# Masks on GpSimd, smaller weight loads, one context accumulator and a new order of steps in an eight-core transformer layer

## The chip, the cores and the metric

The kernel runs on the 8 cores of one Trainium2 chip. Every core works alone on its half of one of the four sequences: the program is the same on all of them, and nothing is exchanged between cores. The metric is the time on the device of the slowest core, in microseconds; it is given as a median of runs. A core has a tensor engine (PE, with its weight loads PEld), a vector engine (DVE), a scalar engine (ACT), GpSimd (POOL) and a sync engine (SP), each with its own queue of instructions that it works off in order, and semaphores tie them together. Loads and stores run on 16 DMA engines; here SP issues nearly all of them, and POOL issues those that cast from float32 to bfloat16.

## What is computed

One transformer layer on x of shape (4, 4096, 1024): attention with 16 heads of 64 between two layernorms, then a feed-forward network with ternary weights between two layernorms, both with a residual.

```python
def _bitlinear(x, w):
    return jnp.einsum('bsi,oi->bso', _act_quant(x), _weight_quant(w))
# _act_quant: scale = 127 / max|x| of the row, round, clip
# _weight_quant: scale = 1 / mean|w|, round to -1, 0, 1

qkv = jnp.einsum('bsh,hf->bsf', layernorm(x), wqkv)
q, k = rope(q), rope(k)
logits = jnp.einsum('bqhd,bkhd->bhqk', q / 8, k)
probs = softmax(logits + causal)
ctx = jnp.einsum('bhqk,bkhd->bqhd', probs, v)
x = x + layernorm(jnp.einsum('bsf,fh->bsh', ctx, wo))
h = silu(bitlinear(layernorm(x), w_gate)) * bitlinear(layernorm(x), w_up)
x = x + layernorm(bitlinear(h, w_down))
```

The mean of |w| runs over a whole weight matrix of 4 million numbers, so every core reads each of the three matrices twice: once for the mean, once to make the ternary weights.

## The kernel before

A core makes keys and values for all 4096 tokens of its sequence (32 tiles of 128) and queries, attention and feed-forward for its own 2048 (16 tiles). The program is built as five lists of instructions, one per engine, in the order in which the Python code emits them: `V`, `A`, `G`, `T` and `P.dma` append to the lists of DVE, ACT, POOL, PE and an issuing engine, with the waits named in `dep`. So the order of the code is the order within every engine. `V` and `G` also put a drain in front of the instruction, unless `dr=False`. All instructions of a matmul helper have one line, L140.

The projection stage. POOL issues the casting loads of `wk`, `wv` and `wq` (24 of them) with some memsets in between; SP loads the first three tiles of x. `build_tables` makes the sine and cosine tables on DVE and ACT. Then a loop over tiles: `ln` (statistics on DVE, three small instructions on POOL, normalising on ACT), `k_unit`, `trk_unit` (transposes of the roped k, and its store), `v_unit`, `trx` (transposes of the normalised tile into `xnT`), and for every other tile `trq_unit` and `q_unit`. `rope_mul` takes two multiplies on DVE (L363, L368) and an add on POOL (L373). Meanwhile ACT sums the absolute values of w_gate and w_up, in blocks of 2 MB (`wst`, L295). The layernorm runs one tile ahead.

The attention stage. It has 640 steps: 8 pairs of heads, in each 4 runs of 512 queries, in a run 8, 16, 24 or 32 blocks of 128 keys; the last eight blocks of each run lie on the diagonal and are masked. A step is `qk` (logits of two heads), `ex` (the exponential on ACT, L660, and on the diagonal the mask multiply, L670, on DVE) and `pv` (product with the values, summed in `cp`). `qk` is emitted two steps ahead. At the end of a run `finish` copies `cp` to `cs` on DVE (L698); four steps later the sums of the row are inverted, sent out to memory (`rcps`) and back as a broadcast (`rbc`), and twelve steps later they are multiplied in (L719, L722) and the result is stored. There are two `cp`. The generator `w_units` gives DVE a piece of the weight work in each step that isn't on the diagonal: 32 sums of |w_down| (L576), the means, and for each of the three matrices 32 pairs of a compare (`wneg`, L607) and a combine into 8-bit weights (L615). Its loads (`wf`) are 1 MB in two buffers. The load of wo, cast by POOL, is issued as the stage begins.

The feed-forward stage. After a fence of everything, a loop over 16 tiles (`t`) emits, in this order: `quant(t-1)` (DVE), `gu(t, 0)`, `gu_post(t, 0)`, `gu(t, 1)`, `trh(t-1, 0)`, `gu_post(t, 1)`, `lna(t+1)`, and so on to `gu(t, 7)`, with four `down(t-1, k)` between them, and at the end `wo_unit(t+2)` and `trxq(t+1)`. `gu` is 8 matmuls for the gate and 8 for up, `gu_post` multiplies them on DVE and takes the largest value; a `gu(t, n)` waits for the product of `gu_post(t, n-2)`. `wo_unit` is the output projection of a tile into `wps2`, `lna` its layernorm and residual, `lnb` the next layernorm and the 8-bit rounding, `trxq` the transposes of the rounded tile. `wps2` is used by `wo_unit` and by `down` in turn. The context is loaded by groups of four tiles (`ctxg`, 1 MB).

Of the kernel before, what the change touches and what calls it, by code (L numbers as in the profile page):

```python
# [13 lines left out]
ALU = mybir.AluOpType  # L14
# [80 lines left out]
def build_nc():  # L95
# [47 lines left out]
    sb = sbuf(es)  # L143
# [4 lines left out]
    acc = sb("acc", [128, 32], F32)  # L148
# [5 lines left out]
    esK = ExitStack()  # L154

    def sbk(name, shape, dt):
        return esK.enter_context(nc.sbuf_tensor(name, shape, dt,
                                                side="right"))

    kbuf = [sbk("kbuf%d" % i, [128, S], BF16) for i in range(2)]  # L160
    vbuf = [sbk("vbuf%d" % i, [128, NKB * 130], BF16) for i in range(2)]
    qbuf = [sbk("qbuf%d" % i, [128, NT], BF16) for i in range(2)]

    l_id = P.dma("sync", "lC0", idn[:], idn_h.ap())
    l_ih = P.dma("sync", "lC1", idh[:], idh_h.ap())
    l_mk = P.dma("sync", "lC2", maskd[:], mask_h.ap())
# [3 lines left out]
    sba = sbuf(esA)  # L170
# [4 lines left out]
    xin = [sba("xin%d" % i, [128, 1024], F32) for i in range(3)]  # L175
    xn = [sba("xn%d" % i, [128, 1024], BF16) for i in range(2)]
# [6 lines left out]
    vst = [sba("vst%d" % i, [128, 8 * 260], BF16) for i in range(2)]  # L183
# [4 lines left out]
    wst = [sba("wst%d" % i, [128, 4096], F32) for i in range(2)]  # L188
# [25 lines left out]

    G(lambda e: e.memset(mhalf[:], -0.5), dr=False)
    G(lambda e: e.memset(onesf[:], 1.0), dr=False)
    for i in range(32):
        g_frq = G(lambda e, i=i: e.memset(
            frq[:, i:i + 1], float(10000.0 ** (-2.0 * i / 64.0))), dr=False)
    wk_ld = load_w(wk, 1024, "lWK")  # L220
    for b in range(2):
        g_ones = G(lambda e, b=b: e.memset(
            bass.AP(vst[b], 64, [[8 * 260, 128], [65, 32]]), 1.0), dr=False)
    wv_ld = load_w(wv, 2048, "lWV")
    wq_ld = load_w(wq, 0, "lWQ")

    def build_tables():
        ang = wst[0][:, 0:1024]
        kk = wst[0][:, 1024:2048]
        rr = wst[0][:, 2048:3072]  # L230
        V(lambda e: e.tensor_tensor(
            bass.AP(wst[0], 0, [[4096, 128], [32, 32], [1, 32]]),
# [4 lines left out]
        for which in range(2):  # L237
# [16 lines left out]
            else:  # L254
# [4 lines left out]
                    bass.AP(wst[0], 2048, [[4096, 128], [32, 32], [1, 32]]),  # L259
# [3 lines left out]
                    bass.AP(wst[0], 2048, [[4096, 128], [32, 32], [1, 32]]),  # L263
# [5 lines left out]
    tab = build_tables()  # L269


    wblocks = [(h, c, which) for which, h in enumerate((wg_h, wu_h))
               for c in range(8)]
    w_use = {0: tab[1], 1: None}
    w_idx = {"i": 0}

    def wsrc(which, c):
        if which < 2:
            h = (wg_h, wu_h)[which]
            return h.ap()[c * 128:(c + 1) * 128, :]  # L280
# [72 lines left out]
    rope = {"n": 0}  # L353
    add_t = {}
# [3 lines left out]
    def rope_mul(ps, t, tok, kb_):  # L358
# [7 lines left out]
            ALU.mult), dep=[tok, add_t.get(n - 2)] + tab, dr=False)  # L366
# [39 lines left out]
    def v_unit(t):  # L406
        i, j = t // 2, t % 2
        tok = proj(t, vps, wv, [wv_ld, v_ev.get(t - 1)])
        if t % 2:
            proj_t[t] = tok  # L410
        v_ev[t] = A(lambda e: e.activation(
            bass.AP(vst[i % 2], j * 130, [[8 * 260, 128], [260, 8], [65, 2],
# [65 lines left out]
    w_ld[0] = wsum_load(0)  # L478
    w_ld[1] = wsum_load(1)
    NW = len(wblocks)  # L480
    ln(0)
    trx(0)
    load_x(3)
    for t in range(1, NKB + 2):
        if t < NKB:
            ln(t)
            if t + 3 < NKB:
                load_x(t + 3)
        if t - 1 < NKB:
            k_unit(t - 1)  # L490
        if 0 <= t - 2 < NKB:
            trk_unit(t - 2)
        if t - 1 < NKB:
            v_unit(t - 1)
        if t < NKB:
            trx(t)
        if 0 <= t - 2 and (t - 2) % 2 == 0:
            trq_unit(t - 2)
        if t - 1 < NKB and (t - 1) % 2 == 0:
            q_unit(t - 1)  # L500
        if t % 2 == 0:
            i = w_idx["i"]
# [653 lines left out]
```

How the kernel before makes its waits and increments, by code:

```python
    def wait(self, eng, dep):  # L48
        for d in dep:
            if not d:
                continue
            sn, val = d
            if val <= 0 or self.waited[eng].get(sn, 0) >= val:
                continue
            self.waited[eng][sn] = val
            h = self.sem[sn][0]
            self.q[eng].append(lambda e, h=h, v=val: e.wait_ge(h, v))
# [1 line left out]
    def emit(self, eng, fn, dep=(), inc=True, dr=None):  # L59
        self.wait(eng, dep)
        if dr is None:
            dr = eng in ("vector", "gpsimd")
        if dr:
            self.q[eng].append(lambda e: e.drain())
        if not inc:
            self.q[eng].append(fn)
            return None
        sn = self.OWN[eng]
        h = self.sem[sn][0]
        self.sem[sn][1] += 1
        self.q[eng].append(lambda e, fn=fn, h=h: fn(e).then_inc(h, 1))
        return (sn, self.sem[sn][1])
# [1 line left out]
    def dma(self, eng, lane, dst, src, dep=()):  # L74
        self.lane(lane)
        self.wait(eng, dep)
        h = self.sem[lane][0]
        self.sem[lane][1] += 16
        self.q[eng].append(
            lambda e, h=h: e.dma_start(dst, src).then_inc(h, 16))
        return (lane, self.sem[lane][1])
```

## Time and profile before

| what | value |
|---|---|
| median of 3 runs | 2158.15 us (2155.5 to 2163.07) |
| the profiled execution | 2162.54 us |
| its span on the slowest core (core 5) | 2160.9 us |
| spans of the eight cores | 2141.4 to 2160.9 us |
| mean granted PE clock, core 5 | 0.897 of full speed |
| busy share PE, DVE, ACT, POOL | 79%, 49%, 39%, 10% |
| projection, to the first logits | 0 to 421.8 us |
| attention, to the last copy of cp | 421.8 to 1230.9 us |
| feed-forward, to the end | 1230.9 to 2160.9 us |

The page's first part gives the busy time of each engine, its second part the same in 40 slices with the clock that PE was granted (1.00 is 2.4 GHz, 0.50 is 1.2 GHz) and the DMA's share, its fifth the costliest groups of instructions. Idle time of an engine counts only where another waits for it, so the stages are read one by one, and in each the wait that ends last. The times below are on the span's own clock.

### The profile page before, as it was taken

To read this page: it belongs to the slowest core of one execution; us is meant where nothing else is said; L and a number is where in the kernel's file an instruction comes from. 1 tells how busy PE (TensorE), PEld (TensorE's weight loads), DVE (VectorE), ACT (ScalarE), POOL (GpSimd) and SP (SyncE) were. 2 spreads that over 40 slices of the span, in tenths; PEclk is the share of its full clock that TensorE was granted. 3 is DMA by queue.
4 is the path that set the end of the run, shared out by engine and by line. 5 is a ranking of instruction groups with operands and counts; after the bars stand their busy time and mean duration, and the time that the engine had idled before them with its cause. 6 is when DMAs were issued, how large, how long until landed. Compare 5 with 4: busy or idle time off the path is not lost.

```text
span 2160.9 us, 26191 instructions; the slowest of 8 cores (2141.4 to 2160.9 us)
## 1 busy us (share of the span) xinstructions
PE 1703.2 (79%) x8450; PEld 702.7 (33%) x8450; DVE 1057.4 (49%) x1697; ACT 833.3 (39%) x950; POOL 214.1 (10%) x369
## 2 busy tenths in 40 slices
PE   0799999735667676668989758999997999799996
PEld 0344444311112121212222224444443444344443
DVE  2466666435566666654232235444444555344543
ACT  0243434334566565658978711111121121121211
POOL 2244444200000000000000000000000000000000
PEclk9999999866678877879989988999999999999998
DMA  9599999765444453542020020000001000100000
GB/s 201 111 196 216 217 211 223 138 179 201 174 138 179 138 181 128 174 139 89 18 72 28 16 71 1 20 20 20 20 20 40 20 20 20 40 20 20 20 10 20
DMA packets 96933, 203.69 MB, mean 94 GB/s; under 512 B 14624, under 2 KB 64416, under 8 KB 88864
## 3 DMA queue, kind: packets, MB, share of 16 engines
q1 hardware_dynamic: 92304, 193.63, 32.4%
q0 software_dynamic: 4496, 8.39, 2.6%
q8 instruction: 71, 1.16, 0.2%
q14 instruction: 62, 0.51, 0.1%
HBM read 176.44 MB, written 33.82 MB: 97 GB/s over the span
## 4 chain that ended last, share of the span: by engine, by line
PE 54%; DMA 14%; DVE 10%; DVEq 7%; ACT 5%; issue 4%; POOLq 4%; POOL 1%; SPq 1%; ACTq 0%
PE wps L140 14%; PE gps L140 9%; PE ups L140 8%; PE cp L140 7%; DVEq L64 7%; DMA wf<-wdt 5%; PE lp L140 4%; POOLq L64 4%; DMA rcps<-rs 4%; PE kps L140 3%; ACT pt L660 3%; PE vps L140 3%; PE qps L140 3%; DVE wneg L607 2%; DMA wf<-wut 2%
## 5 line engine op out<-in xcount | busy, mean ns | idle before, releaser
L660 ACT ACTIVATE pt<-lp 128x1024 bf16<-128x1024 f32 (+3 forms) x640 | 528.4, 943 | 277.6 <-PE lp L140 274.3
L140 PE MATMUL cp<-pt,vbuf 128*65 128x512 bf16 (+3 forms) x1280 | 398.2, 397 | 202.1 <-DVE pt L670 199.7
L140 PE MATMUL wps<-wd,hqT 128*128 128x512 fp8e4 x1024 | 258.9, 411 | 44.2 <-ACT yb L848 42.6
L140 PE MATMUL lp<-qbuf,kbuf 64*128 64x512 bf16 (+3 forms) x1280 | 249.0, 381 | 22.6 <-ACT pt L660 12.2
L140 PE MATMUL gps<-wg,xqT 128*128 128x512 fp8e4 x1024 | 246.5, 384 | 25.6 <-DVE xqT L896 17.8
L928 ACT ACTIVATE sil<-gps,sc 128x512 f32<-128x512 f32 x128 | 86.0, 686 | 429.3 <-PE gps L140 410.5
L140 PE MATMUL ups<-wu,xqT 128*128 128x512 fp8e4 x1024 | 242.0, 379 | 0.0
L140 PEld LDWEIGHTS cp<-pt,vbuf 128*65 128x65 bf16 x1280 | 96.4, 117 | 347.2 <-issue 339.7
L140 PEld LDWEIGHTS lp<-qbuf,kbuf 64*128 64x128 bf16 x1280 | 72.8, 94 | 288.6 <-issue 286.7
L670 DVE TENSOR_TENSOR pt<-pt,maskd 128x256 bf16<-128x256 bf16 x256 | 74.7, 292 | 184.5 <-ACT pt L660 173.8
L140 PEld LDWEIGHTS wps<-wd,hqT 128*128 128x128 bf16 x1024 | 104.4, 104 | 177.0 <-issue 83.4
L935 DVE TENSOR_TENSOR hb<-ups,sil 128x512 f32<-128x512 f32 x128 | 87.7, 685 | 132.5 <-PE ups L140 127.0
L140 PEld LDWEIGHTS gps<-wg,xqT 128*128 128x128 bf16 x1024 | 99.2, 99 | 144.8 <-issue 33.8
L140 PEld LDWEIGHTS ups<-wu,xqT 128*128 128x128 bf16 x1024 | 100.4, 98 | 121.6 <-issue 1.5
L140 PE MATMUL kps<-wk,xnT 128*128 128x512 bf16 x512 | 119.3, 387 | 9.7 <-DVE xnT L338 9.7
L373 POOL TENSOR_TENSOR ktm<-ra,rb 128x1024 bf16<-128x1024 f32 x48 | 113.1, 2356 | 134.3 <-DVE rb L368 132.0
L325 ACT ACTIVATE xn<-xin,st 128x1024 bf16<-128x1024 f32 x32 | 39.7, 1241 | 212.4 <-POOL st L309 212.4
L842 POOL TENSOR_SCALAR sc<-sc 128x1 f32<-128x1 f32 x16 | 3.0, 190 | 1162.9 <-DVE sc L838 1162.9
L140 PE MATMUL vps<-wv,xnT 128*128 128x512 bf16 x512 | 115.7, 379 | 0.0
L140 PE MATMUL wps<-woS,ctxg 128*128 128x512 bf16 x256 | 65.0, 412 | 40.7 <-DMA ctxg<-ctx 35.8
L607 DVE TENSOR_SCALAR wneg<-wf,wthr 128x1024 bf16<-128x1024 f32 x96 | 72.2, 753 | 49.4 <-DMA wf<-wdt 18.6
L938 DVE TENSOR_REDUCE sc<-hb 128x1 f32<-128x512 f32 x128 | 87.8, 686 | 12.4 <-issue 0.9
(110 smaller groups left out, 1432.6 us busy)
## 6 DMA issues: line engine op xcount, KB each, us to landing
wf<-wdt SPq DMA_DIRECT2D x32, 1024.0 KB, 6.0
xin<-xkv SPq DMA_DIRECT2D x32, 512.0 KB, 11.7
wst<-wgt SPq DMA_DIRECT2D x8, 2048.0 KB, 17.3
wst<-wut SPq DMA_DIRECT2D x8, 2048.0 KB, 17.7
wf<-wgt SPq DMA_DIRECT2D x16, 1024.0 KB, 5.6
wf<-wut SPq DMA_DIRECT2D x16, 1024.0 KB, 5.5
vv<-vst SPq DMA_DIRECT2D x16, 520.0 KB, 13.4
kt<-kst SPq DMA_DIRECT2D x16, 512.0 KB, 15.6
```

The lines of the kernel that those rows point to most:

```text
L64: self.q[eng].append(lambda e: e.drain())
L140: return T(lambda e: e.matmul(out, lhsT, rhs, start=start, stop=stop), dep, inc)
L325: xn_t[t] = A(lambda e: e.activation(xn[t % 2][:], x[:], AF.Identity, bias=stc(sl, 16), scale=stc(sl, 15)), dep=[g, trx_t.get(t - 2)])
L373: add_t[n] = G(lambda e: e.tensor_tensor(ktm[kb_][:], ra[b][:], rb[b][:], ALU.add), dep=[v, trk_t.get(kb_)])
L607: V(lambda e, b=b, which=which, z=z: e.tensor_scalar(wneg[z][:], wf[b][:, z * 1024:(z + 1) * 1024], wthr[:, 4 + which:5 + which], 1.0, ALU ...
L660: exp_t[j] = A(lambda e: e.activation(bass.AP(pt[j % 3], 0, [[1024, 128], [512, 2], [1, n]]), bass.AP(lp[j % 2], 0, [[1024, 128], [512, 2] ...
L670: ready[j] = V(lambda e: e.tensor_tensor(ap, ap, mk, ALU.mult), dep=[exp_t[j], l_mk])
L842: G(lambda e: e.tensor_scalar(scc(t, 14), scc(t, 13), 1.0, EPS, ALU.mult, ALU.add), dep=[v])
L928: sil_t[(t, n)] = A(lambda e: e.activation(sil[b][:], gps[b][:], AF.Silu, scale=scc(t, 42)), dep=[tg, prev])
L935: gum[(t, n)] = V(lambda e: e.tensor_tensor(hb[:, n * 512:(n + 1) * 512], ups[b][:], sil[b][:], ALU.mult), dep=[tok, sil_t[(t, n)]], dr=False)
L938: V(lambda e: e.tensor_reduce(scc(t, 44 + n), hb[:, n * 512:(n + 1) * 512], axis=AX, op=ALU.max, apply_absolute_value=True))
```

## The change

Nine things are edited together.

1. Every SBUF tensor is given an address by hand; the tensors of the later stages reuse those of earlier ones.
2. First loads: four tiles of x before the small constants; `wk` before POOL's memsets. The blocks for the absolute sums are 1 MB, cover w_gate alone and begin at tile 3; `build_tables` is emitted after `ln(0)`, `ln(1)` and `trx(0)`.
3. The layernorm runs two tiles ahead (four `xin`, three `xn`), and `trx(t+1)` stands right behind `k_unit(t)`.
4. V is stored by four tiles instead of two. Both pairs of heads that come first are loaded by quarters during the projection.
5. The mask multiply moves from DVE to POOL; `pt` has four buffers instead of three.
6. There is one `cp`, and two `cs` instead of three. Multiplying in the inverse sums comes 20 steps after the run's end instead of 12.
7. Weight loads are 512 KB in five buffers. DVE takes the absolute sums of w_up as well as w_down (64 pieces of 1024 columns), the sums have no drain in front, and a piece is emitted in every step.
8. The load of wo is issued at step 100 instead of at the start of the stage. `wps2` is allocated through attention, and two `wo_unit` with their `lna` are emitted inside the last run of attention; the context is loaded by groups of two tiles, one group further ahead.
9. In the feed-forward loop `gu(t, 0)` comes before `quant(t-1)`, `lna(t+1)` right behind `quant(t-1)`, `lnb(t+1)` behind `gu_post(t, 3)`, and `trxq(t+1)` before `gu(t, 7)`.

The core of the diff:

```diff
-    for t in range(3):
+    for t in range(4):
         load_x(t)
...
-    tab = build_tables()
...
         if j == 3:
             st_v[i] = P.dma(
...
     ln(0)
+    ln(1)
     trx(0)
-    load_x(3)
-    for t in range(1, NKB + 2):
+    tabs["t"] = build_tables()
+    w_use[0] = w_use[1] = tabs["t"][1]
+    for t in range(NKB + 1):
+        if t + 2 < NKB:
+            ln(t + 2)
+        if 1 <= t and t + 3 < NKB:
+            load_x(t + 3)
         if t < NKB:
...
+            k_unit(t)
+        if t + 1 < NKB:
+            trx(t + 1)
+        if t >= 1:
+            trk_unit(t - 1)
         if t < NKB:
...
+            v_unit(t)
+        if t % 2 == 1:
+            trq_unit(t - 1)
+        if t < NKB and t % 2 == 0:
+            q_unit(t)
+        if t == 3:
+            wsum_load(0)
+            wsum_load(1)
+        if t >= 5 and t % 3 != 0:
+            wsum_step()
...
-    wo_ld = P.dma("gpsimd", "lWO",
...
+        units = [("s", w, c, z) for w in (1, 2) for c in range(8)
+                 for z in range(4)]
+        units += [("q", w, c, z) for w in range(3) for c in range(8)
+                  for z in range(4)]
...
+        def neg(k, which):
+            V(lambda e: e.tensor_scalar(
+                wneg[k % 2][:], wf[k % NWF][:], wthr[:, 4 + which:5 + which],
+                1.0, ALU.is_ge, ALU.subtract), dep=[ld[k]])
+
+        def tern(k, which, col):
+            free[k] = V(lambda e: e.scalar_tensor_tensor(
+                w8[which][:, col:col + 1024], wf[k % NWF][:],
+                wthr[:, which:which + 1], wneg[k % 2][:],
+                ALU.is_gt, ALU.add, saturate=False))
...
-            ready[j] = V(lambda e: e.tensor_tensor(ap, ap, mk, ALU.mult),
+            ready[j] = G(lambda e: e.tensor_tensor(ap, ap, mk, ALU.mult),
                          dep=[exp_t[j], l_mk])
...
-            dep = dep + [cp_free[r % 2]]
+            dep = dep + [cp_free["v"]]
...
-        delayed.append((j + 12, part3))
+        delayed.append((j + 20, part3))
...
+    early = {4: lambda: (load_cg(0), load_cg(1), load_xr(0), load_xr(1)),
+             10: lambda: wo_unit(0), 11: lambda: lna(0),
+             16: lambda: wo_unit(1), 17: lambda: lna(1)}
...
+        if j == 100:
+            wo_ld = P.dma(
+                "gpsimd", "lWO",
+                bass.AP(woS, 0, [[8 * 1024, 128], [1024, 8], [1, 1024]]),
+                wo_h.ap().rearrange("(a p) f -> p a f", p=128))
+        wstep()
+        if hp == 7 and s == 3 and kb in early:
+            early[kb]()
...
     for t in range(NOWN + 1):
         gt = t < NOWN
...
+        if gt:
+            gu(t, 0)
         if pr:
             quant(t - 1)
+        if nx and t >= 1:
+            lna(t + 1)
         if gt:
-            gu(t, 0)
             gu_post(t, 0)
             gu(t, 1)
+            gu_post(t, 1)
         if pr:
             trh(t - 1, 0)
         if gt:
-            gu_post(t, 1)
-            if t + 1 < NOWN:
-                lna(t + 1)
...
             gu(t, 6)
             gu_post(t, 6)
+            if nx:
+                trxq(t + 1)
             gu(t, 7)
             gu_post(t, 7)
             if t + 2 < NOWN:
                 load_xr(t + 2)
...
                 wo_unit(t + 2)
-            if t + 1 < NOWN:
-                trxq(t + 1)
```

## Rows read from the trace of the kernel before

**Rows 1.** Windows: span, busy (instructions) PE, PEld, DVE, ACT, POOL; PEclk, DMA share, GB/s.
```profile
92.41:391.70 299.29, 279.20 (x1680) 140.56 (x1681) 188.70 (x239) 112.35 (x85) 127.01 (x126) 0.99 1.03 214
421.80:986.20 564.40, 361.17 (x1534) 103.19 (x1535) 334.69 (x472) 318.74 (x385) 0.94 (x1) 0.76 0.49 161
1315.80:2080.30 764.50, 690.02 (x3457) 321.83 (x3458) 374.69 (x687) 147.82 (x182) 45.83 (x140) 0.95 0.07 22
```
**Rows 2.** Start: chain (start, us), DMA queue of 0 to 75 us, timeline rows.
```profile
23.13 41.12 POOLq L64
...
q1 hardware_dynamic: 1448, 6.47, 28.4%
...
5.70 1.23 DVE L231 TENSOR_TENSOR wst<-pos,frq 128x1024 f32<-128x1024 f32 x1 [5.70 <-DMA pos<-poscol]
...
21.45 1.06 ACT L252 ACTIVATE cosT<-wst 128x1024 f32<-128x1024 f32 x1 [6.05 <-DVE wst L250]
...
68.50 0.69 DVE L338 COPY xnT<-tpx 128x1024 bf16<-128x1024 bf16 x1 [45.47 <-PE tpx L332]
```
**Rows 3.** Timeline of PE in one projection pair: start, us, what [idle before <-releaser].
```profile
305.08 0.61 PE L332 MATMUL tpx<-idn,xn 128*128 128x128 bf16 x8 [0.82 <-ACT xn L325]
...
306.69 3.61 PE L140 MATMUL kps<-wk,xnT 128*128 128x512 bf16 x16 [0.53 <-DVE xnT L338]
```
**Rows 4.** Waits in attention (420 to 1243): us in total, times, longest.
```profile
PE cp L140 <- DVE pt L670: 199.7, 34, 34.7
```
**Rows 5.** Groups by form: busy us, mean ns; the last by line, min/median/max.
```profile
L607 DVE TENSOR_SCALAR wneg<-wf,wthr 128x1024 bf16<-128x1024 f32 x96 | 72.2, 753 | 49.4 <-DMA wf<-wdt 18.6 <-DMA wf<-wgt 11.6 <-DMA wf<-wut 10.8
L615 DVE SCALAR_TENSOR_TENSOR wu<-wf,wthr,wneg 128x1024 fp8e4<-128x1024 f32 x32 | 41.1, 1284 | 3.0
L576 DVE TENSOR_REDUCE acc<-wf 128x1 f32<-128x1024 f32 x16 | 19.5, 1220 | 51.8 <-DMA wf<-wdt 51.2
L670 DVE TENSOR_TENSOR pt<-pt,maskd 128x256 bf16<-128x256 bf16 x256 | 74.7, 292 | 184.5 <-ACT pt L660 173.8 <-issue 1.0
...
L373 POOL TENSOR_TENSOR ktm<-ra,rb x48: 2348/2357/2362, 77.7 to 409.4; 128x1024 bf16<-128x1024 f32 x48
```
**Rows 6.** A window in attention with loads alone; the DMA issue of wo.
```profile
505.00:510.00 5.00, 0.00 (x0) 0.00 (x0) 2.35 (x4) 0.00 (x0) 0.00 (x0) 0.50 1.01 387
...
woS<-wo POOLq DMA_DIRECT2D x1, 2048.0 KB, 35.2
```
**Rows 7.** Timeline: copies at the ends of head pairs 6 and 7.
```profile
1158.06 1.22 DVE L698 COPY cs<-cp 65x1024 f32<-65x1024 f32 x1 [1.03 <-PE cp L140]
...
1230.86 1.22 DVE L698 COPY cs<-cp 65x1024 f32<-65x1024 f32 x1 [0.64 <-PE cp L140]
```
**Rows 8.** Timeline of PE in the feed-forward: its three waits.
```profile
1583.52 1.89 PE L140 MATMUL gps<-wg,xqT 128*128 128x512 fp8e4 x8 [1.00 <-DVE xqT L896]
...
1597.97 5.30 PE L140 MATMUL wps<-wd,hqT 128*128 128x512 fp8e4 x16 [3.04 <-ACT yb L848]
...
1639.75 5.44 PE L140 MATMUL wps<-woS,ctxg 128*128 128x512 bf16 x16 [7.96 <-DMA ctxg<-ctx]
```
**Rows 9.** Timeline of DVE in the same turn, and a window behind PE's wait.
```profile
1588.16 0.69 DVE L935 TENSOR_TENSOR hb<-ups,sil 128x512 f32<-128x512 f32 x1
...
1593.35 0.70 DVE L836 BATCH_NORM_STATS2 sc<-wps 128x6 f32<-128x512 f32 x1
...
1598.50 1.23 DVE L852 TENSOR_TENSOR x<-xr,yb 128x1024 f32<-128x1024 f32 x1 [3.56 <-ACT sil L928]
...
1598.00:1601.00 3.00, 3.00 (x10) 1.16 (x11) 2.41 (x3) 1.32 (x2) 0.00 (x0) 0.68 0.03 8
```
**Rows 10.** Timeline between attention and feed-forward.
```profile
1241.53 0.69 DVE L722 TENSOR_TENSOR ctxb<-cs,rbc 64x512 bf16<-64x512 f32 x1
...
1262.26 0.69 DVE L836 BATCH_NORM_STATS2 sc<-x 128x6 f32<-128x512 f32 x1
...
1272.04 3.25 PE L140 MATMUL gps<-wg,xqT 128*128 128x512 fp8e4 x8 [1.00 <-DVE xqT L896]
```

More of the change, by code:

```diff
@@ L174, in build_nc @@
     wq = sba("wq", [128, 8 * 1024], BF16)
-    xin = [sba("xin%d" % i, [128, 1024], F32) for i in range(3)]
-    xn = [sba("xn%d" % i, [128, 1024], BF16) for i in range(2)]
+    xin = [sba("xin%d" % i, [128, 1024], F32) for i in range(4)]
+    xn = [sba("xn%d" % i, [128, 1024], BF16) for i in range(3)]
     xnT = [sba("xnT%d" % i, [128, 1024], BF16) for i in range(2)]
@@ L187, in build_nc @@
     frq = sba("frq", [128, 32], F32)
-    wst = [sba("wst%d" % i, [128, 4096], F32) for i in range(2)]
+    wst = [sba("wst%d" % i, [128, 2048], F32) for i in range(2)]
     tpx = psa("tpx", [128, 1024], BF16)
@@ new lines, in w_units @@
+        for k in range(NWF):
+            load(k)
+        for k, (kind, which, c, z) in enumerate(units):
+            if kind == "s":
+                sums(k, which * 32 - 16 + c * 4 + z)
+                yield
+            else:
+                if k == 64:
+                    means()
+                    yield
+                neg(k, which)
+                yield
+                tern(k, which, c * 4096 + z * 1024)
+                yield
+            if k + NWF < len(units):
+                load(k + NWF)
@@ L1009, in build_nc @@
     ob_free = {"v": None}
-    load_cg(0)
-    load_xr(0)
-    load_xr(1)
-    load_cg(1)
-    wo_unit(0)
-    lna(0)
-    wo_unit(1)
+    qk(0)
+    qk(1)
+    early = {4: lambda: (load_cg(0), load_cg(1), load_xr(0), load_xr(1)),
+             10: lambda: wo_unit(0), 11: lambda: lna(0),
+             16: lambda: wo_unit(1), 17: lambda: lna(1)}
+    for j in range(NS):
+        hp, s, kb, t0 = steps[j]
+        ex(j)
+        if j + 2 < NS:
+            qk(j + 2)
+        pv(j)
+        while delayed and delayed[0][0] <= j:
+            delayed.pop(0)[1]()
+        if kb == 0 and s == 0 and 1 <= hp and hp + 1 < 8:
+            kv_free[(hp + 1) % 2] = [pv_t[j - 1], qk_t[j]]
+            load_kvq(hp + 1, 0, 4)
+        if j == 100:
[6 more added lines that the diff above has]
+            early[kb]()
+    while wstep():
+        pass
+    for _, fn in delayed:
+        fn()
+    guard_B = [P.now(n) for n in ("sV", "sS", "sG", "sT")]
+    esB.close()
+    for eng in ("vector", "scalar", "gpsimd", "tensor", "sync"):
+        P.wait(eng, guard_B)
+    gps = [psum(esC)("gps%d" % i, [128, 512], F32) for i in range(2)]
+    ups = [psum(esC)("ups%d" % i, [128, 512], F32) for i in range(2)]
+    trp += [psum(esC)("trp%d" % i, [128, 1024], F16) for i in range(2)]
+    load_cg(2)
     lnb(0)
```

388 lines of the change are left out of this document (158 added, 230 removed).

## Prediction, made before the kernel after was run

> **What bounds the kernel now.** I read the stages first: busy time and granted clock of each stretch [rows 1]. The projection runs 14 steady pairs of token tiles in 299.29 us, 21.38 us a pair, with PE busy 93% of it: PE-bound with small waits. The attention stretch from 421.8 to 986.2 has no engine over 64% busy, and PE's granted clock is only 0.76 there; in the feed-forward stretch PE is 90% busy. So the first and the last stage lose a little in each turn, and the middle one loses most. Next come the waits of each stage, by what ends last. At the start it is not a load that PE lacks: POOL's drain holds from 23.13 for 41.12 us, until the last cast weight load has landed, and the first layernorm needs three tiny POOL instructions behind it [rows 2]. In attention the largest wait is PE's for the mask multiply on DVE, 199.7 us in 34 waits [rows 4]: the mask stands in DVE's queue behind weight units (L607, L615, L576 [rows 5]) which themselves wait for DMA. After 986.2 the weight units are gone, and a head pair takes 1230.86 - 1158.06 = 72.8 us [rows 7]. In the feed-forward each turn shows PE waiting 1.00 us for xqT and 3.04 us for yb, the latter followed by 16 matmuls in 5.30 us; every fourth turn waits 7.96 us for ctxg [rows 8].
>
> **Projection.** Two wst loads (4.19 MB) leave the first rush, one xin (0.52 MB) joins. The hardware queue moved 6.47 MB in 28.4% of 75 us, 3.3 us per MB [rows 2], so POOL's drain ends some 12 us earlier, at 52.1. But build_tables now stands behind ln(0), ln(1) and the first xnT copy on DVE. It took from 5.70 to 22.51, 16.8 us, and was hidden under the loads [rows 2]; now the first xnT copy, which ended 4.9 us behind the drain (69.19), ends near 57, the tables near 74, and the first rope, and with it the second k projection, wait for them. k(1) starts near 77.4, runs slow after its wait (some 5.3 us, as in [rows 8]), and with one v and the transposes k(2) starts near 88.3, where it stood at 92.41 (the window's start): 4 us gained, not 12. If the drain does not move, this is 8 us lost. In the steady pairs the layernorm ahead removes 0.82 and 0.53 us [rows 3] and some 0.5 in their shadow. The transpose of q now waits for kst's copy, which stands behind rope and xnT's copy on DVE: between 0 and 1.35 us come back, I take 0.6, the middle. Pair: 20.1; 14 x 1.27 = 18 us. V stored by four tiles and half of the absolute sums moved away lighten DMA only, which ends no wait here: nothing. Projection: -22 us.
>
> **Attention, weight phase.** The masks go to POOL, and a weight step stands in every step, not in 384 of the 640. There are 64 sums instead of 32 (w_up's come from ACT), one for the means and 192 for the thresholds: 257 steps, three head pairs and 17 steps. DVE sets this phase, as its queue also holds the run's copy that frees the one cp. Sums: 64 loads of 0.524 MB at the best rate seen, 387 GB/s [rows 6], are 87 us; DVE needs 64 x 1.22 = 78 [rows 5]. SP also stops at each rcps landing, so I take 97 (87 to 113). First load 8, means 3. Thresholds: 96 x (0.753 + 1.284 + two gaps of 0.09) = 213 [rows 5]. End of a run: copy 1.22 [rows 7], two multiplies of 0.69 [rows 10], a reciprocal and gaps, 3.1; ten of them outside the sums, 31. Waits for rs: 10 (0 to 20). Sum 362 us.
>
> Two costs have no row. The wo load moves to step 100, on POOL's queue, and each mask is preceded by a drain. The drain at the start waited for landed loads [rows 2], and woS took 35.2 us to land [rows 6]. If the same holds, masks 101 to 103 wait, PE behind them, DVE at the run's copy three weight steps (3.3 us) later: 0 to 32 us lost; I take 22, as the load has fewer rivals than at 421. And POOL now reads SBUF while DVE runs two-input work: no row has both. In the projection POOL's add (L373, 2348 to 2362 ns [rows 5]) ran undisturbed beside DVE work that reads PSUM. Bounds: nothing, or 80 masks x 0.7 us = 56 us of DVE time; I take 28, because that nearest row is not of the same kind. The mask itself on POOL: a quarter of L373 is 0.59, the whole 2.36; I take 0.7, since the elements are a quarter, against 0.29 on DVE (L670 [rows 5]).
>
> **Attention, rest.** 383 steps are 4.79 head pairs. Against 72.8: the mask is 0.41 longer, and about one in three of eight lies on the chain of exp, mask, matmul, next logits (1.0 a run); the single cp makes the next run's first product wait for the 1.22 us copy, of which three exps already started hide half (0.6); the normalising now comes 20 steps later, not 12, and takes off some 0.5 of waiting for rbc. Net 1.1 a run (0 to 4.5), 77.2 a head pair, 370 us. Two wo units and two lna in the last run: 7 us of PE. Attention: 362 + 370 + 7 + 22 + 28 = 789 us against 1230.9 - 421.8 = 809: -20 us.
>
> **Feed-forward.** Between the last copy (1230.86) and gu(0) (1272.04) lie 41.2 us [rows 7, 10]. The normalising of the last run (to 1242.2) stays, and lnb(0) with its transpose (1262.26 to 1272.04) stays; the wo and lna between go: 21.1. Turn 0 took 1315.8 - 1272.0 = 43.8; without lna(1) in it and lnb later, eight gu, a transpose and a wo at full clock plus a slow start are 33 (16 matmuls take 3.45: 3.61 by [rows 3], less the 0.16 in which the next group has begun; a gu and a wo have 16, a transpose of eight 0.45). The ctxg waits vanish (two of some 9.6 with their slow matmuls). In the other turns xqT's wait goes (1.00), and yb's (3.04) with its 1.7 us of slow matmuls [rows 8]. But lna(t+1) now stands before gu_post(t,0) on DVE. Walk it from gu(0)'s start: the quantising, begun about then, ends 4.6 later (1583.5 to 1588.16 [rows 8, 9]); lna from its first statistics to the end of its add takes 1593.35 to 1599.73, 6.4 [rows 9], DVE waiting for POOL and ACT in it; then hb 0.7. gu(2) needs that hb, and PE reaches gu(2) after two gu and a transpose, at 7.35. It waits until some 10.8: 3.5 us, and slow matmuls after (at 1598 the granted clock averaged 0.68 of 2.4 GHz after a 3.04 us wait [rows 9]). The turn is 47.1 (13 groups of 16 matmuls, five transposes) + 3.5 + 1.9 = 52.5, against 764.5/14 = 54.6 with the ctxg waits and 53.2 without. 14 x 52.5 = 735; the tail keeps its 2160.9 - 2080.3 = 80.6 but for a slow start, 79. Feed-forward: 21.1 + 33 + 735 + 79 = 868 against 930: -62 us.
>
> **Sum.** -22 - 20 - 62 = -104 us: 2160.9 becomes 2057. The profiled execution took 2162.54 (1.6 outside the span), the median of three 2158.15, so 4.4 less: 2055 us.
>
> **Rivals.** First, *POOL and DVE exclude each other*. For it: threshold units keep DVE busy without pause while 80 masks run. Then DVE loses the whole 56 us: 2083. The Trainium skill, "SBUF — State Buffer", section "Who interferes with whom", says that a DVE instruction in a two-port mode, or with two SBUF inputs, and a GpSimd instruction that reads SBUF hold one port pair in turns, each for its whole length; L607 and L615 would be of these kinds. By that rule the result is this rival's, and no trace here shows it. The same page's box on software descriptors says that such DVE work also starves a POOL-issued load, which speaks against wo's new place; no row here shows that either.
>
> Second, *neither unseen cost is there*: no mask waits for wo, and the engines share. For it: the drain's row stands behind 24 loads, and wo is one; L373's rows show no sharing cost. Then -50: 2005.
>
> Third, *the chain through lna in the feed-forward is shorter* than walked, so gu(2) does not wait: a turn of 47.5, 2055 - 14 x 5 = 1985. Against it: three engines in series, every piece with a row.
>
> Fourth, slower: *the mask on POOL sets the diagonal.* Eight masks a run, one after the other; if one takes m, a run gains about 8 x (m - 0.7) where ACT waits. At the upper bound 2.36 that is 13 us in each of 19 quiet runs: some 2300. It turns slower once m passes 1.4. Against it: a quarter of the elements.
>
> Fifth, *the change doesn't do what it says*: the waits change places (tables for loads, gu(2) for yb, POOL for DVE), within 0.3% of before.
>
> **Numbers.** Forecast 0.36 (2030 to 2080 by itself), first rival 0.28, second 0.22, third 0.05, fourth 0.07, fifth 0.02. The range reaches to the first two rivals and takes in the bounds of the sums (16 us up), the quiet runs and the drain: 1990 to 2115. Measurements of this kernel tell 0.3% from no change. Faster 0.91, same 0.02, slower 0.07.
>
> **What would show it.** Right: k(2) near 88 with tables on DVE before it; pairs near 20.1; no mask wait on DVE; weight units done after some 400 us of attention; a hole in PE at step 100 with POOL's drain; PE's largest feed-forward wait on hb at gu(2), near 3.5. L607 and L615 lengthened, or gaps beside masks, show the first rival. Wrong: a mask over 1.4 us, DVE idle in the threshold phase, or a turn under 48.

## The result, and the profile after

| | before | after |
|---|---|---|
| median | 2156.82 us (4 runs) | 2185.66 us (4 runs, 2182.82 to 2194.89) |
| ratio to before | 1 | 1.0141, 95% interval 1.0099 to 1.0183 |
| span of the profiled execution | 2160.9 us | 2184.5 us |
| projection, to the first logits | 421.8 us | 416.1 us |
| attention, to the last copy of cp | 809 us | 829.7 us |
| feed-forward, to the end | 930 us | 938.7 us |

The kernel became 1.4% slower; 2055 us and a range of 1990 to 2115 were forecast. Against the forecast's own stages the projection ends 16 us late, the attention is 41 us too long and the feed-forward 71 us. Some executions of every kernel are a few per cent longer, with the cores of one die at a lower granted clock; the medians and ratios of the experiments are of the others.

Windows of after, with the columns of [rows 1]. The cut at 415.4, where SP issues the last load of keys, is 0.7 us ahead of the first logits; the cut at 838.2 is where DVE's last weight unit ends; the second line is a part of the third, the absolute sums and the weight means alone:

```profile
90.00:415.40 325.40, 296.73 (x1764) 150.46 (x1792) 198.46 (x249) 93.95 (x90) 134.09 (x129) 0.97 0.61 171
426.60:549.60 123.00, 56.65 (x242) 15.96 (x240) 85.06 (x80) 51.82 (x60) 11.36 (x17) 0.73 0.88 290
415.40:838.20 422.80, 253.34 (x1042) 69.15 (x1042) 324.00 (x309) 221.01 (x262) 109.26 (x109) 0.72 0.76 237
838.20:1245.80 407.60, 346.76 (x1551) 100.48 (x1552) 59.45 (x86) 319.36 (x381) 101.97 (x155) 0.90 0.13 44
1300.00:2100.00 800.00, 702.77 (x3442) 324.94 (x3454) 373.52 (x684) 148.84 (x180) 44.50 (x136) 0.95 0.06 21
```

The weight phase is shorter than the 564 us of [rows 1], and what follows it is longer. In the feed-forward PE is busy 88% of the stretch, against 90% before: the old waits are gone, but others stand in their place. PE's waits from 1245 to the end (us in total, times, longest), and then the two of one turn in the timeline of PE, answering [rows 8]:

```profile
PE gps L140 <- DVE hb L911: 55.3, 15, 4.2
PE wps L140 <- DVE hqT L872: 46.8, 15, 3.5
```
```profile
1372.16 2.79 PE L140 MATMUL gps<-wg,xqT 128*128 128x512 fp8e4 x8 [3.53 <-DVE hb L911]
1395.78 1.67 PE L140 MATMUL wps<-wd,hqT 128*128 128x512 fp8e4 x6 [3.16 <-DVE hqT L872]
```

The first is the wait at gu(2) that was forecast (3.5 us). The second, before `down(t-1, 2)`, was not. DVE's timeline ahead of it shows why:

```profile
1386.55 0.69 DVE L812 BATCH_NORM_STATS2 sc<-x 128x6 f32<-128x512 f32 x1
...
1391.04 1.22 DVE L844 TENSOR_REDUCE sc<-yb 128x1 f32<-128x1024 f32 x1 [2.90 <-ACT yb L841]
...
1393.47 0.75 DVE L853 TENSOR_SCALAR xq<-yb,sc 128x1024 f16<-128x1024 f32 x1
...
1394.94 0.69 DVE L872 TENSOR_SCALAR hqT<-trp 128x1024 bf16<-128x1024 f16 x1
```

`lnb(t+1)`, with POOL and ACT in its middle, holds DVE for 8.4 us, and the copy of hqT that PE needs, made of the transposes `trh(t-1, 2)`, stands behind it. `down(t-1, 2)` then runs its 16 matmuls in 5.30 us (at 1338.26) instead of 3.62. From one such `down` to the next (1338.26 to 1395.78) a turn of the loop over tiles takes 57.5 us; the forecast walked to 52.5.

In the projection, the chain of after (start, us, what) has a load in it, and the timeline of SP shows what it stood behind:

```profile
110.07 1.47 SPq L80
111.59 1.23 SPq L80
112.87 16.48 DMA xin<-xkv
```
```profile
108.91 0.38 SPq L80 DMA_DIRECT2D vv<-vst  x1
109.65 0.38 SPq L80 DMA_DIRECT2D qt<-qst  x1
110.07 2.75 SPq L80 DMA_DIRECT2D wst<-wgt  x2
112.87 1.17 SPq L80 DMA_DIRECT2D xin<-xkv  x1
```

DVE's waits for xin between 90 and 415 are 28.9 us in 8. The kernel before has none: there a load was issued three tiles ahead of the layernorm that reads it, now it is issued one tile ahead.

### The profile page after: what moved, and what is told of

Its sections match the earlier page's. It is cut to its first block, busy times and chain, and to the rows that moved or that the text cites. A ratio compares the mean times of both kernels' runs of the same rounds, so it can differ in the third digit from the quotient of the medians.

```text
span 2184.5 us, 26238 instructions; the slowest of 8 cores (2168.3 to 2184.5 us)
## 1 busy us (share of the span) xinstructions
PE 1722.8 (79%) x8402; PEld 702.5 (32%) x8450; DVE 1036.5 (47%) x1458; ACT 816.7 (37%) x950; POOL 421.4 (19%) x626
## 4 chain that ended last, share of the span: by engine, by line
PE 31%; DVE 16%; DVEq 14%; issue 10%; DMA 10%; ACT 10%; POOLq 4%; POOL 4%; SPq 1%; ACTq 0%
DVEq L64 14%; PE wps L140 9%; ACT pt L663 7%; PE gps L140 5%; PE ups L140 5%; PE cp L140 4%; POOLq L64 4%; DMA xin<-xkv 3%; DVE wneg L602 3%; POOL pt L673 2%; DMA wf<-wdt 2%; PE kps L140 2%; PE lp L140 2%; DMA wf<-wut 2%; DVE sc L812 2%
## 5 line engine op out<-in xcount | busy, mean ns | idle before, releaser
L663 ACT ACTIVATE pt<-lp 128x1024 bf16<-128x1024 f32 (+3 forms) x640 | 536.9, 929 | 272.4 <-PE lp L140 268.4
L673 POOL TENSOR_TENSOR pt<-pt,maskd 128x256 bf16<-128x256 bf16 x256 | 208.2, 813 | 595.7 <-ACT pt L663 553.0
L140 PE MATMUL gps<-wg,xqT 128*128 128x512 fp8e4 x1024 | 260.7, 401 | 57.8 <-DVE hb L911 55.3
L140 PE MATMUL wps<-wd,hqT 128*128 128x512 fp8e4 x1024 | 252.8, 404 | 46.8 <-DVE hqT L872 46.8
L140 PE MATMUL lp<-qbuf,kbuf 64*128 64x512 bf16 (+3 forms) x1280 | 255.2, 392 | 23.3 <-ACT pt L663 12.9
L140 PE MATMUL ups<-wu,xqT 128*128 128x512 fp8e4 x1024 | 248.9, 387 | 0.0
L701 DVE COPY cs<-cp 65x1024 f32<-65x1024 f32 x32 | 39.0, 1220 | 245.4 <-PE cp L140 244.3
L140 PEld LDWEIGHTS ups<-wu,xqT 128*128 128x128 bf16 x1024 | 102.8, 100 | 130.6 <-issue 17.2
L140 PE MATMUL vps<-wv,xnT 128*128 128x512 bf16 x481 | 109.2, 379 | 1.6
L579 DVE TENSOR_REDUCE acc<-wf 128x1 f32<-128x1024 f32 x64 | 77.3, 1218 | 54.0 <-DMA wf<-wut 38.2
L602 DVE TENSOR_SCALAR wneg<-wf,wthr 128x1024 bf16<-128x1024 f32 x96 | 79.6, 829 | 22.3 <-DMA wf<-wut 5.4
```

The source lines that it names most:

```text
L140: return T(lambda e: e.matmul(out, lhsT, rhs, start=start, stop=stop), dep, inc)
L579: V(lambda e: e.tensor_reduce(acc[:, col:col + 1], wf[k % NWF][:], axis=AX, op=ALU.add, apply_absolute_value=True), dep=[ld[k]], dr=False)
L602: V(lambda e: e.tensor_scalar(wneg[k % 2][:], wf[k % NWF][:], wthr[:, 4 + which:5 + which], 1.0, ALU.is_ge, ALU.subtract), dep=[ld[k]])
L663: exp_t[j] = A(lambda e: e.activation(bass.AP(pt[j % 4], 0, [[1024, 128], [512, 2], [1, n]]), bass.AP(lp[j % 2], 0, [[1024, 128], [512, 2] ...
L673: ready[j] = G(lambda e: e.tensor_tensor(ap, ap, mk, ALU.mult), dep=[exp_t[j], l_mk])
```

## The experiments

Each is the kernel after with the edit shown; where an expectation lists more edits, the diff shows the new one alone. Ratios are to the kernel before, so 1.0141 is the kernel after.

**lnb behind the hqT copy**

```diff
-        if nx:
-            lnb(t + 1)
         if pr:
             trh(t - 1, 2)
             down(t - 1, 1)
+        if nx:
+            lnb(t + 1)
```

> The changed kernel with one move in the feed-forward turn: lnb(t+1) is emitted after trh(t-1, 2) and down(t-1, 1), so on DVE the copy of hqT comes ahead of the layernorm's chain. Theory (the layernorm, which waits for POOL and ACT in the middle, stands in DVE's queue in front of the hqT copy that down(t-1, 1) needs): the wait on hqT (46.8 us in 15 waits) and the slow matmuls behind it go, a turn falls from 57.5 to about 52.5 us, the kernel by about 70 us to 2115. Rival (DVE has too much to do in the middle of the turn, in any order): the wait turns up at a later copy or at gu(4), and less than 20 us are gained.

Measured: 2135.83 us, ratio 0.99 (0.9869 to 0.993). The timeline of PE at two consecutive gu(2):

```profile
1502.30 3.57 PE L140 MATMUL gps<-wg,xqT 128*128 128x512 fp8e4 x8 [3.60 <-DVE hb L911]
1555.83 0.59 PE L140 MATMUL gps<-wg,xqT 128*128 128x512 fp8e4 x1 [3.60 <-DVE hb L911]
```

A turn is 53.5 us, the wait on hqT is left once (1.6 us), and the feed-forward takes 879 us (last copy at 1274.85, end at 2154.0), 60 less. The theory holds, with one name to set right: the `down` that waited is `down(t-1, 2)`, which reads the copy of `trh(t-1, 2)`; the expectation names `down(t-1, 1)`. The median fell by 50 and not by 70, and no profile of a median execution shows why. The profiled one, at 2155.57 us the slowest of ten, lost it in the projection, which ended at 442.5 on its slowest core, and DVE's waits up to 460 us (core 0, whose span is 2108.3, then core 7, 2154.0) show that the loads cost each core differently:

```profile
DVE st L338 <- DMA xin<-xkv: 32.6, 9, 9.1
```
```profile
DVE st L338 <- DMA xin<-xkv: 66.9, 11, 9.4
```

**The loads of x earlier**

```diff
-        if 1 <= t and t + 3 < NKB:
-            load_x(t + 3)
+        if t == 0:
+            load_x(4)
+        if t + 5 < NKB:
+            load_x(t + 5)
```

> The changed kernel with the loads of x in the projection issued two steps earlier (load_x(t + 5) behind ln(t + 2), with the four xin buffers it has; t + 3 before). Theory (the load is issued one step ahead of the layernorm that needs it, and SP's queue holds it back behind stores and wst loads that wait for DVE and ACT): DVE's waits for xin go, and the projection ends 12 to 20 us earlier. Rival (the transfers themselves are late, their bandwidth being shared, or PE is the bound of these pairs in any case): under 5 us.

Measured: 2182.7 us, ratio 1.0106 (1.0078 to 1.0135). DVE waits for xin no more, and the chain runs through PE (start, us, what):

```profile
108.73 3.45 PE kps L140 x16
...
128.83 3.45 PE kps L140 x16
...
169.39 3.45 PE kps L140 x16
```

A pair takes 20.10 us, as forecast, and the projection ends at 401.5, 14.6 us earlier. On the eight cores it ends between 399.4 and 401.6, where after has 404.8 to 416.1. From the first copy to the last, however, the attention takes 821.8 us (425.72 to 1247.55) instead of 808.8: the gain is given back while DVE makes the absolute sums, which wait 67.2 us for their loads instead of 52.7. The copy that ends the fourth run comes at 567.4, against 568.6 in after. The late load is thus shown as the projection's loss, but in this kernel it is worth only 0.3%, about what can be told.

**Two context buffers**

```diff
-    cp = psb("cp", [128, 1024], F32)
+    cp = [wps2, psb("cp", [128, 1024], F32)]
...
-            dep = dep + [cp_free["v"]]
+            dep = dep + [cp_free[r % 2]]
```

> The changed kernel with two context buffers again: even runs use wps2's banks, which stand idle until the last run. Theory (the one buffer makes each run's first product wait for the copy, with slow matmuls behind it): PE's wait for cs (108 us in 30) goes, the head pairs without weight work fall from 81 to 84 us to 77 to 79, and in the weight phase PE no longer stops behind DVE's queue; 25 to 45 us. Rival (the mask on POOL, not the buffer, lengthens the head pairs, and DVE alone sets the weight phase): head pairs stay over 80, under 10 us.

Measured: 2154.06 us, ratio 0.9982 (0.9962 to 1.0002), 34 us less than after, as the theory had it. One head pair without weight work, from its copy to the next such copy, in after, in this kernel, and an earlier one in before (the last answers [rows 7]):

```profile
1064.68 1.22 DVE L701 COPY cs<-cp 65x1024 f32<-65x1024 f32 x1 [23.53 <-PE cp L140]
...
1146.40 1.22 DVE L701 COPY cs<-cp 65x1024 f32<-65x1024 f32 x1 [21.45 <-PE cp L140]
```
```profile
1028.61 1.22 DVE L703 COPY cs<-cp 65x1024 f32<-65x1024 f32 x1 [19.63 <-PE cp L140]
...
1103.50 1.22 DVE L703 COPY cs<-cp 65x1024 f32<-65x1024 f32 x1 [20.22 <-PE cp L140]
```
```profile
1001.33 1.22 DVE L698 COPY cs<-cp 65x1024 f32<-65x1024 f32 x1 [1.03 <-PE cp L140]
...
1080.10 1.22 DVE L698 COPY cs<-cp 65x1024 f32<-65x1024 f32 x1 [1.23 <-PE cp L140]
```

Three such pairs take 79.5, 84.4 and 81.7 us in after, 75.8, 74.5 and 74.9 here: the one buffer costs 6.8 us a head pair, 1.7 a run, where 0.6 was forecast. The wait itself is 20.0 us in 18 from 843 on, and the matmuls are slower with it. Over 16 runs of the same work, in after and in this kernel,

```profile
869.10:1195.20 326.10, 282.33 (x1282) 81.74 (x1280) 44.64 (x64) 266.65 (x321) 85.39 (x128) 0.91 0.13 45
```
```profile
847.80:1151.00 303.20, 274.13 (x1282) 82.40 (x1280) 46.01 (x64) 263.95 (x321) 86.52 (x128) 0.95 0.14 49
```

PE is idle for 15 us less (43.8 and 29.1) and busy for 8 us less, at a granted clock of 0.95 instead of 0.91. In before the pairs take 78.8, 78.0 and 72.8 us: the forecast had taken the shortest of three as its base.

**Masks on DVE**

```diff
-            ready[j] = G(lambda e: e.tensor_tensor(ap, ap, mk, ALU.mult),
+            ready[j] = V(lambda e: e.tensor_tensor(ap, ap, mk, ALU.mult),
```

> The changed kernel with the masks on DVE, as they were before. Theory A (POOL's mask and DVE's weight units share a port): L607's mean falls from about 1.38 to 1.28 us and L602's from 0.83 to 0.75. Theory B (they do not): both stay. Under either the hole that the load of wo leaves in front of the masks (some 19 us) goes, and the head pairs without weight work fall by 3 to 5 us as the mask costs 0.29 instead of 0.7 us; against that PE waits for masks behind weight units again, and DVE gets 80 masks of 0.29 us more in the weight phase. In all between 25 us faster and 40 us slower.

Measured: 2209.87 us, ratio 1.0231 (1.02 to 1.0263). Groups by form (busy us, mean ns), of after and of this kernel:

```profile
L673 POOL TENSOR_TENSOR pt<-pt,maskd 128x256 bf16<-128x256 bf16 x256 | 208.2, 813 | 595.7 <-ACT pt L663 553.0 <-issue 42.8
L602 DVE TENSOR_SCALAR wneg<-wf,wthr 128x1024 bf16<-128x1024 f32 x96 | 79.6, 829 | 22.3 <-DMA wf<-wut 5.4 <-DMA wf<-wdt 4.0 <-DMA wf<-wgt 3.9
L607 DVE SCALAR_TENSOR_TENSOR wg<-wf,wthr,wneg 128x1024 fp8e4<-128x1024 f32 x32 | 44.3, 1385 | 3.0
```
```profile
L602 DVE TENSOR_SCALAR wneg<-wf,wthr 128x1024 bf16<-128x1024 f32 x96 | 72.3, 753 | 14.8 <-DMA wf<-wut 3.7 <-DMA wf<-wgt 1.1 <-issue 0.8
L607 DVE SCALAR_TENSOR_TENSOR wg<-wf,wthr,wneg 128x1024 fp8e4<-128x1024 f32 x32 | 41.1, 1285 | 3.1 <-issue 0.2
```

Theory A holds: POOL's masks lengthen DVE's threshold units, by 7.3 us over L602 and 9 over the three groups of L607, 16 in all, where 28 were forecast. So the mask on POOL is worth having in this kernel: taken back to DVE it costs some 20 us net (1.0231 against 1.0141), with PE's wait for the mask at 127.5 us in 75 from 415 to 835. In the trace this stands in the very first run: on the mean of the cores its copy comes 36.7 us behind the first logits instead of 21.5, because the masks stand behind absolute sums that wait for loads. From there to the last copy it takes 803 us against 807.

**wo at another step, and the last run's lna in two parts**

```diff
-        if j == 100:
+        if j == 128:
...
-             10: lambda: wo_unit(0), 11: lambda: lna(0),
-             16: lambda: wo_unit(1), 17: lambda: lna(1)}
+              9: lambda: wo_unit(0), 10: lambda: lna(0),
+             13: lambda: (lnc(0), lnd(0)),
+             16: lambda: wo_unit(1), 17: lambda: lna(1),
+             20: lambda: (lnc(1), lnd(1))}
```

`lnc` is lna's ACT instruction, `lnd` its add.

> The changed kernel with two moves in the attention stage, far apart in time, each read at its own place in the trace. First, the load of wo goes from step 100, in the middle of a diagonal, to step 128, ahead of 24 steps without a mask. Theory (POOL's drain ahead of the next mask waits until the load has landed): no mask waits for it, the hole of 19.6 us in PE goes, and the kernel gains the 15 us that DVE stood idle in it. Rival (the load itself takes bandwidth or descriptor time from the weight stream wherever it stands): the same loss appears as DVE waiting for wf. Second, in the last run the ACT instruction of lna(0) and lna(1) is emitted three steps after its statistics instead of at once. Theory (it stands in ACT's queue ahead of the exps while DVE and POOL work out its operands, and PE waits 5.6 us each time): the last run falls from 50.6 to about 40 us. Rival (the wo products themselves and the slow clock behind them cost this time): it stays over 47 us. In all 20 to 27 us by the theories, under 8 by the rivals.

Measured: 2188.45 us, ratio 1.0153 (1.0132 to 1.0174): no gain. The hole in after, in the timelines of POOL, PE and DVE:

```profile
597.80 1.10 POOL L80 DMA_DIRECT2D woS<-wo  x1
617.57 0.66 POOL L673 TENSOR_TENSOR pt<-pt,maskd 128x256 bf16<-128x256 bf16 x1 [18.68 <-issue]
...
618.38 0.60 PE L140 MATMUL cp<-pt,vbuf 128*65 128x256 bf16 x2 [19.55 <-POOL pt L673]
...
621.00 1.22 DVE L701 COPY cs<-cp 65x1024 f32<-65x1024 f32 x1 [14.92 <-PE cp L140]
```

At step 128 it is gone (the longest wait for a mask is 1.6 us), so the drain's rule is shown: the mask waited 18.7 us for a load that took 19.6 to land. It is the drain that waits and not POOL as such: at the start of after, POOL's memsets, which have no drain, ran from 5.95 us on, ahead of the first cast load's landing (issued at 1.56, and none lands in under 7.0 us). The copy that ends run 5 comes 38.3 us behind that of run 3 instead of 52.4. But the two runs after it, during which wo now lands, take 83.2 us instead of 74.8: DVE waits in them 6.2 us for the row sums (`rs`) to land and 2.3 for `wf`, where after has neither. From the first copy to the last 5.7 us are left (on the mean of the cores 10: 797 against 807), and the total shows nothing of it, as the projection ended 2 us later in the profiled execution. The last run fell from 50.6 to 48.2 only on the slowest core; the other seven take 44.5 to 45.6, where after has 51.5 to 52.9. PE's waits for ACT in it went from two of some 5 us to 2.21 and 2.98, since three steps of 0.87 us do not cover the 3.3 us from the first of the statistics to ACT's instruction (1211.44 to 1214.73). Both rivals had a part.

**The feed-forward turn without waits**

```diff
+        if nx and t >= 1:
+            lna(t + 1)
+            lnc(t + 1)
         if gt:
             gu(t, 0)
         if pr:
             quant(t - 1)
-        if nx and t >= 1:
-            lna(t + 1)
...
         if pr:
             trh(t - 1, 0)
+        if nx and t >= 1:
+            lnd(t + 1)
```

> The changed kernel with lnb(t+1) behind trh(t-1, 2) and down(t-1, 1), as in the run before, and lna(t+1) parted: its statistics and its ACT instruction ahead of quant(t-1) on DVE, its add behind gu_post(t, 1) and the first hqT copy; the last run's lna parted as in the run beside this one. Theory (gu(2) waits 3.5 us because the layernorm, with POOL and ACT in its middle, stands on DVE between the quantising and the product of gu(0); parted, the quantising fills that middle): the waits on hb go, a turn falls to 47.5 to 48.5 us (57.5 in the changed kernel, 53.5 with lnb moved alone), and the kernel to about 2040 us. Rival (DVE's work up to gu(2) is too long in any order): gu(2) still waits over 2 us and the turn stays over 51 us, the kernel over 2090.

Measured: 2054.16 us, ratio 0.9518 (0.948 to 0.9557). Two consecutive gu(2) in the timeline of PE:

```profile
1519.37 1.89 PE L140 MATMUL gps<-wg,xqT 128*128 128x512 fp8e4 x8
...
1566.68 0.59 PE L140 MATMUL gps<-wg,xqT 128*128 128x512 fp8e4 x2
```

The turn is 47.3 us, and nothing in it waits: the 47.1 that the forecast had summed from PE's work alone. The feed-forward takes 800 us. The whole kernel stands 14 us over the expectation, the profiled execution (2064.43) 24; 17 of these are its late projection (first copy at 454.5 instead of 437.0).

**All corrections**

> All corrections at once on the changed kernel: x loads two steps earlier, two context buffers, the load of wo at step 128, lna parted and lnb behind the hqT copy, masks on POOL only while there are weight units (the first 257 steps) and on DVE behind that, and the first lnb of the feed-forward ahead of the last run's normalising. Theory (each loss stands in its own stage, so the gains add): 15 us in the projection, 44 by the second buffer, 15 at wo, 11 in the last run, 130 in the feed-forward, some 10 at its start and 8 by the masks; 1945 to 1975 us. Rival (gains in one stage are given back in the next, or the engines meet elsewhere): over 2010 us.

Measured: 1999.38 us, ratio 0.9262 (0.9247 to 0.9278), above the 1975 expected. The feed-forward kept its gain (800.4 us) and the projection ended at 401.0. The attention did not add up: 774 us from the first copy to the last, 35 less than after, where some 78 had been summed. The part with weight work, to the copy of run 13, took 400.8 us against 406.8, although the hole at wo was gone. PE's time went to another wait: ahead of DVE by its second buffer, it stood 63.1 us at the matmul of the weight means, which needs DVE's last absolute sum (15.7 us in after, 59.2 with two buffers alone):

```profile
540.28 0.56 PE L140 MATMUL wps<-wsum,onesf 128*128 128x4 f32 x2 [63.11 <-DVE wsum L591]
```

The first lnb ahead of the normalising gave little (gu(0) 19.0 us behind the last copy instead of 21.4), as the transposes still waited for the normalising (17.2 us). The masks on DVE gave nothing beside two buffers: the head pairs without weight work average 75.6 us over the cores, 75.2 in the run with two buffers and the masks on POOL. So DVE, and the loads it waits for, pace the weight phase whatever PE loses in it.

**The weight steps spread out**

```diff
-        wstep()
+        if (j + 1) * 257 // 560 > j * 257 // 560:
+            wstep()
```

First alone on the kernel after:

> The changed kernel with one edit: its 257 weight steps are spread over the first 560 attention steps (one at about every second step) instead of standing in each of the first 257. Theory (a weight step takes DVE 1.0 to 1.2 us and waits for its load, an attention step without one takes PE 0.94 to 1.0 us, so with one in every step DVE and its loads set the pace for 257 steps, some 400 us, in which PE is two thirds busy at a lowered clock; spread out, PE sets it): 640 steps at 0.94 to 1.02 us with the stalls of the one buffer, 600 to 680 us from the first context copy to the last instead of 809; 130 to 200 us faster than the changed kernel. Rival (each run's copy waits behind weight steps and their loads on DVE, and with one buffer PE waits for each copy, so the loss is spread out, too): under 60 us faster.

Measured: 2088.4 us, ratio 0.9693 (0.9652 to 0.9734): 97 us less than after, between the two. From the first copy to the last 705 us instead of 809; the one buffer still made PE wait at 31 copies (35.2 us), and the load of wo, still at step 100, 24.3 us for one mask.

Then with the corrections, over 560 and over 420 steps:

> All corrections of the run before last in one kernel (masks on POOL throughout, though), with the weight steps spread over 560 steps, the last run's lna instructions three steps later still, and the first transposes of the feed-forward ahead of the last run's normalising. Theory (PE sets the pace of the attention as soon as DVE has a step of slack): from the first copy to the last 620 to 660 us where the version with all corrections took 774, and 8 us less between the last copy and gu(0); 1840 to 1890 us. Rival (the loads and DVE's queue still pace it): over 1950.

> The same with the weight steps spread over 420 steps. Theory (a weight step and its waits take DVE 1.5 us on the mean, 400 us for 257, so they fit under 420 steps of 0.94 us barely, under 560 with room): 0 to 30 us slower than the spread over 560. Rival (only the number of steps without weight work counts): 40 to 60 us slower.

Measured: 1881.75 us, ratio 0.872 (0.8706 to 0.8735), and 1909.4 us, ratio 0.8846 (0.8831 to 0.8861), both as their theories had them. Windows of the version with all corrections and of the spread over 560:

```profile
400.00:850.00 450.00, 278.50 (x1166) 77.56 (x1166) 333.03 (x334) 244.68 (x293) 104.19 (x106) 0.73 0.73 225
```
```profile
400.00:1060.00 660.00, 548.59 (x2520) 162.90 (x2520) 367.66 (x387) 519.58 (x627) 191.25 (x252) 0.91 0.57 179
```

DVE's weight work is the same, but it is no longer crowded into the first 450 us, and PE runs 83% busy at a granted clock of 0.91 instead of 62% at 0.73. The attention takes 660 us from the first copy to the last, and gu(0) starts 11.5 us behind the last copy instead of 21.4. This version is 12.8% faster than before. Its other edits were not run apart; the run before shows what the pacing does alone.

## Why the prediction was wrong

| step | forecast | measured in after |
|---|---|---|
| k(2) starts | 88.3 | 88.47 |
| projection ends | 400 | 416.1 (401.5 with loads earlier) |
| weight phase, with 22 for wo and 28 for the ports | 412 | 422.3 |
| of it, to the first threshold unit | 108 | 133.5 |
| of it, from there on | 304 | 288.8 |
| lost to the ports | 28 | 16 |
| hole at step 100 | 22 | 18.7 on POOL, 14.9 on DVE |
| mask on POOL | 0.7 | 0.67 undisturbed |
| head pair without weight work | 77.2 | 81.9 |
| two wo units in the last run | 7 | 18.7 |
| wait at gu(2) | 3.5 | 3.53 |
| feed-forward turn | 52.5 | 57.5 |

**The feed-forward** failed at one step, the turn of 52.5: the turn was walked as far as gu(2) and then closed with "13 groups of 16 matmuls, five transposes". That lnb stands ahead of the hqT copy on DVE was not walked. It stood there in before, too, but PE came late to that copy, held by the wait for yb [rows 8] and the slow matmuls behind it, and found it made:

```profile
1612.30 0.69 DVE L896 TENSOR_SCALAR hqT<-trp 128x1024 bf16<-128x1024 f16 x1
...
1614.36 3.62 PE L140 MATMUL wps<-wd,hqT 128*128 128x512 fp8e4 x16
```

The change took the wait for yb away, and this cover with it. The turn's missing 5 us are the 3.2 of the wait and 1.7 of slow matmuls. With lnb behind the copy the turn is 53.5. The third rival's turn without a wait at gu(2) was not this kernel's, but a different order reaches it (47.3).

**The projection** failed at "lighten DMA only, which ends no wait here": that was true of before, where a load of x had three tiles' time. The change moved the layernorm ahead and left `load_x` where it was, behind stores and weight blocks in SP's queue. The pair of 20.1 us was right once the load is early.

**Attention.** The weight phase came out 10 us over its sum, and that it is so near is partly luck: the absolute sums with their first load and the means took 133.5 us instead of 108, since their loads moved 290 GB/s and not the 387 of the best rate seen, and the thresholds took 15 us less than summed, with 12 less at the ports and 7 less at wo. The rest was 31 us over, at two mis-sized terms. The base of 72.8 us was one pair out of three; their mean is 76.5, and the 4.4 us that were added to it would have made 80.9. Inside that increment the single buffer was too small (1.7 a run, not 0.6) and the mask too large: with one buffer and the masks on DVE the pairs take 80.8, 79.2 and 81.7 us, so POOL's mask costs 1.3 a pair there, 0.3 a run and not 1.0. What the fourth pt buffer and the later normalising gave was not separated. And the last run was costed by PE's work alone: it takes 50.6 us where the other long runs without weight work take 31.9. Behind each wo unit ACT's queue held lna's instruction in front of the next exp until DVE and POOL had its operands (ACT's wait for it: 7.06 and 7.23 us).

**The rivals.** The first had its cause right and its size wrong: DVE lost 16 us, not 56. The timelines of POOL and DVE beside each other in a diagonal:

```profile
561.12 0.92 POOL L673 TENSOR_TENSOR pt<-pt,maskd 128x256 bf16<-128x256 bf16 x1 [0.16 <-ACT pt L663]
562.20 1.45 POOL L673 TENSOR_TENSOR pt<-pt,maskd 128x256 bf16<-128x256 bf16 x1 [0.16 <-issue]
```
```profile
560.53 0.98 DVE L602 TENSOR_SCALAR wneg<-wf,wthr 128x1024 bf16<-128x1024 f32 x1
561.61 1.51 DVE L607 SCALAR_TENSOR_TENSOR wg<-wf,wthr,wneg 128x1024 fp8e4<-128x1024 f32 x1
```

Most threshold units beside a mask take 0.23 us longer (0.75 to 0.98, 1.28 to 1.51), whether one mask or two run beside them, and a mask beside them grows from 0.67 to as much as 1.50. So POOL lost more than DVE: its 256 masks took 208.2 us where 256 of 0.667 are 171, 37 us against 16. The Trainium skill, "SBUF — State Buffer", section "Who interferes with whom", lets the two exclude each other for a whole instruction; the trace agrees that they interfere, but DVE lost 0.23 us in such a unit, not 0.67. The second rival is out, as both costs came, at 16 us and 15. The fourth did not come about: from 842 on all 145 masks took 0.67 us, and the runs without weight work paid 0.3 us each, not 13. The fifth, that the waits only change places, had 0.02 and was the nearest to what happened, though not within its 0.3%: tables for loads was no loss, but gu(2) and hqT came for yb, xin for xnT, the copy for the mask. It ended slower since in the attention and the feed-forward the new waits are longer than the old ones. The chances were wrong in the same way: the forecast and the first three rivals, 0.91 together, share one sum in which no unlisted wait appears.

## What to carry to other kernels

When a wait is removed, walk every engine's queue once round the whole loop, past the first new wait to the point where the walk began, with loads, POOL and ACT in it; the wait that goes was the cover for the next. A chain that crosses engines (DVE to POOL to ACT and back) should be parted so that other work of the first engine stands in its middle, and never be put ahead of a copy that PE needs. Side work that fills one engine belongs spread over the whole stage at the pace at which the bound engine can ignore it: here that alone took 104 us from the first copy to the last, where all other corrections of the attention together took 35.

## What had not been expected of the hardware

POOL's two-input bf16 mask and DVE's threshold units slow each other, but only in part: a unit lost 0.23 us on DVE beside masks of 0.67 us, while the masks lost more than twice as much in all. DVE's absolute sums, with one input, kept their 1.22 us in the seven cases beside masks. The load of wo issued on POOL landed in 19.6 us at step 100, while DVE stood idle for more than half of it, and in 22.4 at step 128 with threshold units on DVE for most of it, against 35.2 in [rows 6]: beside these units it landed 2.8 us later. In the profiled execution with lnb behind the hqT copy the wait for the same loads was 32.6 us on one core and 66.9 on another, and the spans of its cores spread over 46 us.
